# One 20-slot in-place ring for input and output, VectorE additions, held stores, and an earlier bias product

### What does this kernel compute?

```python
# x: (128, 64, 1024) f32; cond: (128, 128); K = 8
h = gelu(cond @ W0 + b0)              # exact gelu
h = gelu(h @ W1 + b1)
att = softmax(h @ W2 + b2)            # (128, 8)
agg_w = einsum('bk,koi->boi', att, weight)      # (128, 64, 64)
agg_b = att @ bias_k                            # (128, 64)
out = x + einsum('boi,bih->boh', agg_w, x) + agg_b[:, :, None]
```

### What was edited?

Input and output share one ring of 20 slots: the additions write their results over the input quad. A slot is loaded again only after its store has completed. VectorE does both additions of a quad, once all 16 matmuls of that quad are done. ScalarE does no addition; its queue holds the store of quad g until the load of quad g + 5 (at most 31) has landed and both additions are done. The bias product and the copy of the attention that it reads move ahead of the first half of the mixing.

```diff
--- before.py
+++ after.py
@@ -21,8 +21,8 @@
     T = P // Q
     QUADS = B // T
     TW = 2 * H
-    IN_SLOTS = 12
-    OUT_SLOTS = 7
+    SLOTS = 20
+    LEAD = 5
     TR = 4
     TG = P // TR // K
     assert B == P == cond.shape[1] == w0.shape[1] == w1.shape[1]
@@ -41,8 +41,8 @@
         def sem(name):
             return ctx.enter_context(nc.semaphore(name))
 
-        ring_in = sb("ring_in", [P, IN_SLOTS, 2, H])
-        ring_out = sb("ring_out", [P, OUT_SLOTS, 2, H])
+
+        ring = sb("ring", [P, SLOTS, 2, H])
         blocks = sb("blocks", [P, PAIRS, 2, P // 2])
         wsets = sb("wsets", [P, 2, P])
         att_blocks = sb("att_blocks", [P, TG, 2, PAIRS])
@@ -81,8 +81,8 @@
 
         cond_in, w0_in, w1_in, w2_in = sem("cond_in"), sem("w0_in"), sem("w1_in"), sem("w2_in")
         wsets_in, bias_sets_in = sem("wsets_in"), sem("bias_sets_in")
-        x_in = [sem(f"x_in{k}") for k in range(IN_SLOTS)]
-        stored = [sem(f"stored{k}") for k in range(OUT_SLOTS)]
+        x_in = [sem(f"x_in{k}") for k in range(SLOTS)]
+        stored = [sem(f"stored{k}") for k in range(SLOTS)]
         identity_zeroed, identity_ready = sem("identity_zeroed"), sem("identity_ready")
         unfold_zeroed, unfold_ready = sem("unfold_zeroed"), sem("unfold_ready")
         ones_ready, blocks_zeroed = sem("ones_ready"), sem("blocks_zeroed")
@@ -95,8 +95,8 @@
         bias_widened, bias_summed, bias_ready = sem("bias_widened"), sem("bias_summed"), sem("bias_ready")
         bank_mixed = sem("bank_mixed")
         copied_low, copied_high = sem("copied_low"), sem("copied_high")
-        multiplied = [sem(f"multiplied{r}") for r in range(2)]
-        added = [sem(f"added{r}") for r in range(2)]
+        multiplied = sem("multiplied")
+        added = sem("added")
 
         block = ctx.enter_context(nc.Block())
 
@@ -116,9 +116,9 @@
         @block.sync
         def _(sp):
             for g in range(QUADS):
-                if g >= IN_SLOTS:
-                    sp.wait_ge(multiplied[1], g - IN_SLOTS + 1)
-                sp.dma_start(ring_in[:, g % IN_SLOTS, :, :], x_quads[g]).then_inc(x_in[g % IN_SLOTS], 16)
+                if g >= SLOTS:
+                    sp.wait_ge(stored[g - SLOTS], 16)
+                sp.dma_start(ring[:, g % SLOTS, :, :], x_quads[g]).then_inc(x_in[g % SLOTS], 16)
 
         @block.gpsimd
         def _(pool):
@@ -162,19 +162,15 @@
                         last = nc.scalar.copy(to, source)
                     last.then_inc(copied_high, 1)
 
-            act.wait_ge(bias_ready, 1)
             for g in range(QUADS):
-                act.wait_ge(multiplied[1], g + 1)
-                if g >= OUT_SLOTS:
-                    act.wait_ge(stored[g % OUT_SLOTS], 16 * (g // OUT_SLOTS))
-                nc.scalar.activation(ring_out[:, g % OUT_SLOTS, 1, :], out_bank(g, 1), ACT.Identity,
-                                     bias=bias_mixed[:, 1, g:g + 1]).then_inc(added[1], 1)
-                act.wait_ge(added[0], g + 1)
-                act.wait_ge(added[1], g + 1)
-                act.dma_start(out_quads[g], ring_out[:, g % OUT_SLOTS, :, :].rearrange("p r h -> p (r h)")
-                              ).then_inc(stored[g % OUT_SLOTS], 16)
-            for k in range(OUT_SLOTS):
-                act.wait_ge(stored[k], 16 * ((QUADS - 1 - k) // OUT_SLOTS + 1))
+
+                ahead = min(g + LEAD, QUADS - 1)
+                act.wait_ge(x_in[ahead % SLOTS], 16 * (ahead // SLOTS + 1))
+                act.wait_ge(added, 2 * g + 2)
+                act.dma_start(out_quads[g], ring[:, g % SLOTS, :, :].rearrange("p r h -> p (r h)")
+                              ).then_inc(stored[g % SLOTS], 16)
+            for k in range(SLOTS):
+                act.wait_ge(stored[k], 16 * ((QUADS - 1 - k) // SLOTS + 1))
 
         @block.vector
         def _(dve):
@@ -207,15 +203,15 @@
             nc.vector.tensor_scalar(att[:], exps[:].unsqueeze(1).to_broadcast([B, TR * TG, K]), inv_sum[:], None,
                                     ALU.mult).then_inc(att_ready, 1)
 
+            dve.wait_ge(att_turned, 1)
+            nc.vector.tensor_copy(att_t[:], att_ps[0:K, :]).then_inc(att_copied, 1)
             dve.wait_ge(mask_ready, 1)
-            dve.wait_ge(att_turned, 1)
             for s in range(2):
                 last = nc.vector.tensor_tensor(
                     out=att_blocks[:, :, s, :],
                     in0=att_ps.rearrange("p (n s) -> p s n", s=2)[:, s:s + 1, :].to_broadcast([P, TG, PAIRS]),
                     in1=group_mask[:].unsqueeze(2).to_broadcast([P, TG, PAIRS]), op=ALU.mult)
             last.then_inc(att_blocked, 1)
-            nc.vector.tensor_copy(att_t[:], att_ps[0:K, :]).then_inc(att_copied, 1)
 
             dve.wait_ge(bias_summed, 1)
             for t in range(T):
@@ -233,11 +229,10 @@
 
             dve.wait_ge(bias_ready, 1)
             for g in range(QUADS):
-                dve.wait_ge(multiplied[0], g + 1)
-                if g >= OUT_SLOTS:
-                    dve.wait_ge(stored[g % OUT_SLOTS], 16 * (g // OUT_SLOTS))
-                nc.vector.tensor_scalar(ring_out[:, g % OUT_SLOTS, 0, :], out_bank(g, 0), bias_mixed[:, 0, g:g + 1],
-                                        None, ALU.add).then_inc(added[0], 1)
+                dve.wait_ge(multiplied, g + 1)
+                for r in range(2):
+                    nc.vector.tensor_scalar(ring[:, g % SLOTS, r, :], out_bank(g, r), bias_mixed[:, r, g:g + 1],
+                                            None, ALU.add).then_inc(added, 1)
 
         @block.tensor
         def _(pe):
@@ -262,6 +257,13 @@
             pe.wait_ge(att_ready, 1)
             nc.tensor.transpose(att_ps, att[:].rearrange("b g k -> b (g k)"), identity[:]).then_inc(att_turned, 1)
 
+            pe.wait_ge(att_copied, 1)
+            pe.wait_ge(bias_widened, 1)
+            for r in range(2):
+                last = nc.tensor.matmul(bias_ps[:, r, :], bias_wide[:, r, :, :].rearrange("k t q -> k (t q)"), att_t[:],
+                                        start=True, stop=True)
+            last.then_inc(bias_summed, 1)
+
             def mix(u):
 
                 for t in range(TR):
@@ -281,13 +283,6 @@
             pe.wait_ge(unfold_ready, 1)
             pe.wait_ge(att_blocked, 1)
             mix(0)
-
-            pe.wait_ge(att_copied, 1)
-            pe.wait_ge(bias_widened, 1)
-            for r in range(2):
-                last = nc.tensor.matmul(bias_ps[:, r, :], bias_wide[:, r, :, :].rearrange("k t q -> k (t q)"), att_t[:],
-                                        start=True, stop=True)
-            last.then_inc(bias_summed, 1)
             pe.wait_ge(bias_ready, 1)
             mix(1)
 
@@ -295,17 +290,17 @@
             pe.wait_ge(copied_low, TR)
             pe.wait_ge(copied_high, TR)
             for g in range(QUADS):
-                pe.wait_ge(x_in[g % IN_SLOTS], 16 * (g // IN_SLOTS + 1))
+                pe.wait_ge(x_in[g % SLOTS], 16 * (g // SLOTS + 1))
                 for r in range(2):
                     if g >= 2:
-                        pe.wait_ge(added[r], g - 1)
+                        pe.wait_ge(added, 2 * (g - 2) + r + 1)
                     for b in range(HB):
                         for c in range(2):
                             last = nc.tensor.matmul(out_bank(g, r)[c * C:(c + 1) * C, b * BANK:(b + 1) * BANK],
                                                     blocks[:, 2 * g + c, r, :],
-                                                    ring_in[:, g % IN_SLOTS, c, b * BANK:(b + 1) * BANK],
+                                                    ring[:, g % SLOTS, c, b * BANK:(b + 1) * BANK],
                                                     start=True, stop=True)
-                    last.then_inc(multiplied[r], 1)
+                last.then_inc(multiplied, 1)
 
 
 # ---- launch: one core; inputs and outputs as the reference has them ----
```

### Where does the old version spend its time?

The page is one execution under the profiler, slowest core; times in us unless marked ns, Lnnn a source line. Parts: engine busy times, 40 slices in busy tenths (PEclk is TensorE's granted clock), DMA queues, the critical chain, the costliest instruction groups (busy, mean ns, idle before and its releaser), DMA issues.

```text
span 173.0 us, 1478 instructions
## 1 busy us (share of the span) xinstructions
PE 131.3 (76%) x562; PEld 45.8 (26%) x562; DVE 57.1 (33%) x66; ACT 48.4 (28%) x54; POOL 7.9 (5%) x9
## 2 busy tenths in 40 slices
PE   0282980599999999999999997478297987269760
PEld 0151420133333333333333321112022222013210
DVE  1704099323532353244224422022022322022220
ACT  0240289122234223422332243010202231221320
POOL 8900000000000000000000000000000000000000
PEclk9999999579999999999999999879969999999995
DMA  5999999909999999999999999999999999999965
GB/s 162 408 370 409 409 409 409 401 15 351 347 423 425 425 422 429 417 427 419 428 421 424 424 423 425 425 424 429 420 423 419 424 420 422 425 425 425 397 263 242
DMA packets 14060, 67.53 MB, mean 390 GB/s; under 512 B 1252, under 2 KB 1766, under 8 KB 9958
## 3 DMA queue, kind: packets, MB, share of 16 engines
q1 hardware_dynamic: 8704, 33.56, 48.7%
q10 hardware_dynamic: 5350, 33.89, 46.8%
HBM read 33.89 MB, written 33.55 MB: 390 GB/s over the span
## 4 chain that ended last, share of the span: by engine, by line
DMA 52%; PE 34%; DVE 7%; ACTq 2%; ACT 1%; issue 1%; SPq 0%; DVEq 0%
DMA ring_in<-in_x_dram 47%; PE psum L304 31%; DVE blocks L231 5%; DMA bias_sets<-in_L_cond_bias_k_dram 5%; PE psum L269 1%; PE psum L274 1%; ACT ring_out L170 1%; DVE bias_mixed L223 1%; PE psum L288 0%; DVE att_blocks L213 0%; ACTq L145 0%; ACTq L140 0%; ACTq L139 0%; PE psum L263 0%; ACTq L138 0%
## 5 line engine op out<-in xcount | busy, mean ns | idle before, releaser
L304 PE MATMUL psum<-ring_in,blocks 128*64 128x512 f32 x512 | 117.8, 618 | 23.3 <-DMA ring_in<-in_x_dram 17.3
L239 DVE TENSOR_SCALAR ring_out<-psum,bias_mixed 128x1024 f32<-128x1024 f32 x32 | 41.1, 1283 | 93.9 <-PE psum L304 93.9
L304 PEld LDWEIGHTS psum<-ring_in,blocks 128*64 128x64 f32 x512 | 38.8, 142 | 103.0 <-issue 76.2
L170 ACT ACTIVATE ring_out<-psum,bias_mixed 128x1024 f32<-128x1024 f32 x32 | 35.6, 1113 | 101.8 <-PE psum L304 101.8
L162 ACT COPY blocks<-psum 64x256 f32<-64x256 f32 x16 | 9.3, 581 | 7.0 <-PE psum L274 6.8
L231 DVE COPY blocks<-psum 64x256 f32<-64x256 f32 x16 | 9.3, 583 | 0.3
L134 POOL MEMSET blocks<- 64x4096 f32 x2 | 7.0, 3506 | 0.1
L269 PE MATMUL psum<-att_blocks,wsets 32*128 32x512 f32 x16 | 4.2, 1135 | 2.0 <-DVE bias_mixed L223 1.0
L246 PE MATMUL psum<-identity,cond_sb 128*128 128x128 f32 x1 | 0.5, 474 | 5.0 <-DMA cond_sb<-in_cond_dram 5.0
L274 PE MATMUL psum<-eyes,unfold 32*128 32x512 f32 x16 | 3.9, 1056 | 0.0
L193 DVE COPY unfold<-eyes 128x32 f32<-128x32 f32 x2 | 3.1, 3054 | 0.0
(11 more groups left out here) (32 smaller groups left out, 12.4 us busy)
## 6 DMA issues: line engine op xcount, KB each, us to landing
ring_in<-in_x_dram SPq DMA_DIRECT2D x32, 1024.0 KB, 22.4
out_dram<-ring_out ACTq DMA_DIRECT2D x32, 1024.0 KB, 10.6
w_sb<-in_L_cond_W_dram ACTq DMA_DIRECT2D x2, 64.0 KB
wsets<-in_L_cond_weight_dram ACTq DMA_DIRECT2D x1, 128.0 KB, 9.6
cond_sb<-in_cond_dram ACTq DMA_DIRECT2D x1, 64.0 KB, 4.2
b_sb<-in_L_cond_b_dram ACTq DMA_DIRECT2D x2, 0.5 KB
w_sb<-in_L_cond_W_dram ACTq DMA_DIRECT2D x1, 4.0 KB
b_sb<-in_L_cond_b_dram ACTq DMA_DIRECT2D x1, 0.0 KB
```

Source lines behind the costliest of these rows:

```text
L170: nc.scalar.activation(ring_out[:, g % OUT_SLOTS, 1, :], out_bank(g, 1), ACT.Identity, bias=bias_mixed[:, 1, g:g + 1]).then_inc(added[1], 1)
L239: nc.vector.tensor_scalar(ring_out[:, g % OUT_SLOTS, 0, :], out_bank(g, 0), bias_mixed[:, 0, g:g + 1], None, ALU.add).then_inc(added[0], 1)
L304: last = nc.tensor.matmul(out_bank(g, r)[c * C:(c + 1) * C, b * BANK:(b + 1) * BANK], blocks[:, 2 * g + c, r, :], ring_in[:, g % IN_SLOTS, ...
```

### How fast was the old version?

| what | value |
|---|---|
| median time, three runs | 173.85 us |
| the profiled execution's own time | 174.84 us |
| its span in the trace | 173.0 us |
| bytes moved | 67.53 MB (HBM read 33.89, written 33.55), mean 390 GB/s |
| busy share | PE 76%, DVE 33%, ACT 28%, PE loads 26%, POOL 5% |
| chain that ended last | DMA 52%, PE 34%, DVE 7% |
| first and last main matmul start | 32.1 and 166.7 us |
| issue of the last store | 168.54 us |
| moved in 0 to 10 us, 10 to 20 us, 30 to 35 us | 294, 400, 375 GB/s |

### What was expected?

The prediction took DMA to bound the data pass: bytes moved at queue rates up to 163.5 us, plus 2 us for the last store, gave a 165.5 us span; with 0.85 us more, about 166.2 us, range 164.4 to 169.2 us.

### Did it help?

New time over old: 0.968, so faster.

| | before | after |
|---|---|---|
| median time | 173.97 us (173.72 to 174.61, 4 runs) | 168.34 us (167.95 to 169.1, 4 runs) |
| span of the profiled execution | 173.0 us | 166.6 us |
| that execution's own time | 174.84 us | 168.41 us |

The first row has the three runs of above and a fourth. The ratio is 0.968, with a 95% interval of 0.963 to 0.972: the kernel is 5.6 us faster. The forecast was 166.2 us, with a range of 164.4 to 169.2 us.

The account below looks back on a forecast made before the run.

Parts of the forecast that it names:

- The bound and the two holes: Data pass: DMA-bound at 424 GB/s, except 45 GB/s from 35 to 40 us and 254 GB/s in the last 8 us.
- the held stores cover the last quad: After the last load: at least five stores, 12.4 us of traffic, cover 3.68 us of matmuls and two additions of 1.28 us.
- VectorE has time for both additions of a quad: Each quad of the data pass: VectorE's 2.57 us of additions fit under TensorE's 3.43 us.
- the earlier bias product is worth little: Start of the data pass: it begins some 2 us sooner, worth little while loads fill the queues.
- The risk that the forecast named: Middle and end: stores alone drain near 254 GB/s and waiting reloads leave the load queue short; about 175 us.
- the sum: Whole kernel: 11.0 MB by 30 us, 2.7 MB in 6.5 us, 53.8 MB in 127 us, then 2 us; span 165.5 us.
- The step from span to time: After the whole span: 0.85 us added, by which the median time stood over the span before.

### Why was the prediction right, and where its sum was off?

**Main cause.** The kernel is bound by its queues, which carry 424 GB/s when loads and stores are both due. Before, the 12 input slots, 12.58 MB, were as good as full at 34.7 us. The next load was issued at 37.9 us and the first store at 39.2 us, so 35 to 40 us carried 45 GB/s. The loads' queue before, from 0 to 34.7 us (packets, MB, share of 16 engines):

```profile
q1 hardware_dynamic: 3254, 12.55, 92.9%
```

More slots for input close that hole, and this alone gives the measured gain: the kernel before with 15 slots in and 4 out, and nothing else changed, took 168.88 us, a ratio to the kernel before of 0.965 (0.959 to 0.971), where the whole change has 0.968 (0.963 to 0.972). From 30 to 50 us the traffic rose from 298 to 416 GB/s in it. With the 12 and 7 slots kept and all the rest of the change made, the ratio was 0.989 (0.982 to 0.996).

**The bound and the two holes.** The forecast had the time bound by the queues, and the gain in two stretches in which they are not full: before the first store, and behind the last load. Both were right. From 50 to 140 us both kernels run at 424 GB/s, and the 6.4 us between the spans lie in the two ends: 5.5 us from 30 to 50 us, 0.9 us after 140 us. The Trainium skill, "DMA: Bandwidth & Descriptors", section "Measured (HBM→SBUF, 128 partitions, SWDGE, issued from GpSimd)", has 425 GB/s for a load of 16 MB. The loads of 1 MB alone moved less here, 408 to 412 GB/s from 20 to 40 us; the 424 of loads and stores together is near the page's figure, but of other traffic.

**That the held stores cover the last quad** was right, but the net worth was small. The forecast said that a store held until the load five quads ahead has landed leaves at least five stores for the time after the last load. In the trace after, all loads were in by 149 us and 6.4 MB of stores, six of them, were still to move. With the hold alone taken away all loads were in by 157.6 us with 2.5 MB of stores to move, the last window lost 2.6 us more, and the time was 170.69 us, a ratio of 0.973 (0.968 to 0.978): by the ratios the hold is worth 0.8 us, with intervals that overlap. Two kernels without a hold also differ at the end: the changed kernel without it lost 5.4 us there, the kernel before with 15 and 4 slots 3.8. In the latter one of the last quad's two additions runs beside the second half of its matmuls, so that 1.11 us follows them; in the changed kernel 2.48 us follow them. That this is the reason for the 1.6 us was not run alone, as the ring differs too. So the hold first repays what the two additions in a row seem to cost, and 0.9 us are left against the end before.

**That VectorE has time for both additions of a quad** was right: 2.48 us against 3.43 us from quad to quad. The move had no measurable worth: with one addition back on ScalarE the time was 168.85 us, a ratio of 0.964 (0.958 to 0.970).

**That the earlier bias product is worth little** was right too. The data pass starts at 30.5 us for 32.1, but the first store is issued at 39.0 us for 39.2, as 2.48 us of additions now follow the quad's last matmul, where 1.11 us did. With the bias product put back the ratio was 0.967 (0.959 to 0.975).

**The risk that the forecast named did not come.** It was that the stores left at the end would drain at some 254 GB/s, and that reloads that wait for whole stores would leave the middle short, to 175 us. The stores ran at 423 GB/s from 155 to 160 us, and the middle at 424. The 254 GB/s of the last 8 us before were gaps, not a rate: in that stretch nothing moved from 167.8 to 169.2 us, around the issue of the last store at 168.54 us, nor in the last 1.2 us.

**What was off** is the sum, by 2.1 us: 166.2 us against 168.34. Three things make it up.

- The step from span to time was taken as 0.85 us, the median of the three runs before less the span of a fourth execution. The profiled execution's own time, 174.84 us, stood beside its span of 173.0: 1.8 us. After it is 168.41 less 166.6, again 1.8 us. This is 0.9 us of the miss.
- The span was put at 165.5 us and was 166.6. The sum took 424 GB/s without a break from 36.5 us on, which makes 66.05 MB at 160 us; the trace has 65.74 MB there, as 30 to 50 us ran at 414 GB/s and 130 to 150 us at 416. That is 0.7 us. The other 0.4 us lies after 160 us.
- The terms as they stand, 165.5 and 0.85 us, add up to 166.35 us and not to 166.2. This is the last 0.15 us.

### What carries over to other kernels?

In a kernel bound by its queues, look for the stretches in which they are not full, and price each by its length and its missing rate; here 5.5 of the 6.4 us lay in one of 20 us. Before computing can start, the number of input slots times the size of a load is all the work that the queues have, so slots should go to the side that fills first: here 15 and 4 in place of 12 and 7 gave in two numbers, within the intervals, what a new ring, a hold and a move of additions gave together. No other split was run. Convert a span into a time with the profiled execution's own time, not with the median of others: in every execution here that has both, the time was 1.7 to 1.9 us above the span.

### What did the runs show of the hardware that was not expected?

Where both queues have work, they get equal numbers of packets and not equal bytes. The queues of the kernel after, from 50 to 100 us (packets, MB, share of 16 engines; q10 has the stores, q1 the loads):

```profile
q10 hardware_dynamic: 1906, 13.82, 65.5%
q1 hardware_dynamic: 1904, 7.34, 35.9%
```

1,906 packets of one and 1,904 of the other, but 13.82 MB against 7.34 MB: stores get 276 GB/s and loads 147. A store moves rows of 8 KB and a load rows of 4 KB, and the packets come to 7.3 and 3.9 KB on average. No run here changed the length of the rows, so that this sets the shares is argued and not shown. The kernel before has the same counts in this stretch, 1,899 and 1,903; with 12 and 7 slots and the rest of the change they were 1,837 and 2,011. At 147 GB/s a load of 1 MB takes 7.1 us against TensorE's 3.43 us for a quad, so TensorE eats up the lead of the loads: in the kernel before with 15 and 4 slots the chain is one wait for loads from 118.2 to 158.2 us. The Trainium skill, "DMA: Bandwidth & Descriptors", section "Queues, rings and completion order", says that each engine goes round the queues that have work for it and changes at packet bounds; the nearly equal counts agree.

A second thing: the queues alone with loads carried 408 to 412 GB/s between 20 and 40 us, with loads and stores 424, and with stores alone 423. And a store's time from issue to landing, 12.4 us (median) in the kernel before with 15 and 4 slots, did not make its four output slots a bound: the additions waited for stores, VectorE's 40.3 us in all, but the traffic of the middle stayed at 424 GB/s.
